# SyncE issues the transfer of v's second half in front of its wait for k's lower part

## The edit

In section s = 0 the transfer `v_copy(1)`, with its wait for the products that read the old `v_st[1]`, moves from behind the k copies and the load of w to between the q copies and the wait for k's lower part. Waits, transfers and their sizes are the same; the order on SyncE is not.

```diff
                     sp.wait_ge(q_lo_s, p + 1)
                     past(sp, sT_ps, QT * (unit(i, s) + 1))
                     q_copies(s, 0, qk0_s)
+                if s == 0 and is_turn(i):
+
+                    past(sp, o_ps, pair(i, s))
+                    v_copy(1)
+                if is_pair(p):
                     sp.wait_ge(k_lo_s, p + 1)
                     k_copies(s, 0, qk0_s)
                     if is_pair(p + 1):
                         load_wqk(p + 1)
-                if s == 0 and is_turn(i):
-
-                    past(sp, o_ps, pair(i, s))
-                    v_copy(1)
                 if is_pair(p):
                     past(sp, sT_ps, QT * (unit(i, s) + 2))
                     q_copies(s + 1, 1, qk1_s)
```

## The program it belongs to

```python
def step(carry, kv):
    o, m, l = carry
    kj, vj = kv
    s = jnp.einsum('bhnqd,bhkd->bhnqk', qb, kj) * scale
    m_new = jnp.maximum(m, s.max(axis=-1))
    p = jnp.exp(s - m_new[..., None])
    alpha = jnp.exp(m - m_new)
    l_new = alpha * l + p.sum(axis=-1)
    o_new = (alpha[..., None] * o + jnp.einsum('bhnqk,bhkd->bhnqd', p, vj)) / l_new[..., None]
    return ((o_new, m_new, l_new), None)

x = x + 0.5 * _L0_ffn_ref(_layernorm(x, axis=-1), ...)
x = x + _L0_attn_ref(_layernorm(x, axis=-1), Wq, Wk, Wv, Wo)
x = x + 0.5 * _L0_ffn_ref(_layernorm(x, axis=-1), ...)
```

## Where the time went without the edit

| what | value |
|---|---|
| time, median of 3 runs | 747.31 us (742.37 to 751.05) |
| the profiled execution: its own time / span | 753.59 us / 751.8 us |
| TensorE clock granted, mean | 0.956 |
| PE busy | 669.7 us, 89% |
| DVE busy | 511.8 us, 68% |
| ACT busy | 470.5 us, 63% |
| chain that ended last | PE 66%, DMA 10%, ACT 8%, DVE 7% |
| of it, DMA v_st<-v_next | 7% |
| v_st<-v_next, 256 KB, issue to landing | 3.3 us median (2.6 to 4.3), x32 |
| w<-w_split, 256 KB, issue to landing | 3.0 us median, x33 |
| k_hl<-qk_pair, 128 KB, issue to landing | 2.4 us median, x128 |

### One profiled run, no edit

How to read it: one execution, slowest core, us unless ns; L and a number is a source line. 1 busy time by engine, 2 the same in 40 slices (tenths; PEclk the granted TensorE clock), 3 DMA queues, 4 the chain that set the end, 5 groups by cost and what they waited for, 6 DMA issues and landing times.

```text
span 751.8 us, 12899 instructions
## 1 busy us (share of the span) xinstructions
PE 669.7 (89%) x3176; PEld 452.2 (60%) x3176; DVE 511.8 (68%) x1383; ACT 470.5 (63%) x872; POOL 183.1 (24%) x159
## 2 busy tenths in 40 slices
PE   1799947899988989899899988989898899996997
PEld 0699835555655656565565655656565554446996
DVE  7577756677757667676766867667675764276776
ACT  2333324777876778787687877878686787123332
POOL 5050002323323223223233223233222332000000
PEclk9999957999999999999999999999999999998999
DMA  7040026554747465475745657465474750000000
GB/s 229 6 169 29 0 65 153 146 155 124 191 105 209 112 168 156 116 191 140 192 127 138 180 130 206 114 166 161 114 186 114 210 136 15 1 0 1 15 14 28
DMA packets 82499, 88.54 MB, mean 118 GB/s; under 512 B 8496, under 2 KB 53552, under 8 KB 82352
## 3 DMA queue, kind: packets, MB, share of 16 engines
q1 hardware_dynamic: 79824, 87.06, 43.7%
q10 hardware_dynamic: 2656, 1.25, 0.6%
HBM read 17.50 MB, written 4.19 MB: 29 GB/s over the span
## 4 chain that ended last, share of the span: by engine, by line
PE 66%; DMA 10%; ACT 8%; DVE 7%; SPq 5%; issue 3%; ACTq 0%; POOL 0%; DVEq 0%
PE psY L958 11%; DMA v_st<-v_next 7%; PE psB L999 7%; PE psB L990 7%; PE psA L976 6%; PE psA L981 6%; PE psB L901 6%; PE psY L901 3%; PE psA L1118 3%; ACT pT L455 3%; PE psM L866 3%; PE psA L868 2%; PE psA L866 2%; PE psA L867 2%; PE psM L868 2%
## 5 line engine op out<-in xcount | busy, mean ns | idle before, releaser
L351 POOL TENSOR_TENSOR half<-e_sb 128x512 f32<-128x512 f32 x128 | 162.0, 1275 | 420.5 <-ACT e_sb L444 240.5
L738 DVE TENSOR_REDUCE bmax<-psA 128x16 f32<-128x1024 f32 x128 | 156.6, 1224 | 97.1 <-PE psA L981 96.7
L455 ACT ACTIVATE pT<-psB 128x512 f32<-128x512 f32 x256 | 151.3, 607 | 58.2 <-PE psB L999 57.3
L444 ACT ACTIVATE e_sb<-psA,dd 128x512 f32<-128x512 f32 x256 | 164.0, 707 | 6.4 <-DVE dd L742 6.0
L990 PE MATMUL psB<-q_hh,k_hl 128*128 128x512 f32 x256 | 98.1, 422 | 32.1 <-ACT pT L455 31.9
L958 PE MATMUL psY<-pT,v_st 128*64 128x512 f32 x512 | 124.3, 607 | 0.0
L730 DVE TENSOR_REDUCE bsum<-half 128x16 f32<-128x512 f32 x128 | 87.2, 681 | 42.5 <-POOL half L351 42.5
L999 PE MATMUL psB<-q_lc,k_hb 81*128 81x512 f32 x256 | 96.5, 418 | 0.6 <-ACT q_lc L500 0.4
L976 PE MATMUL psA<-k_hl,q_hh 128*128 128x512 f32 x256 | 87.3, 424 | 3.4 <-DVE xT_lo L590 1.4
L415 ACT ACTIVATE e_sb<-psA 128x512 f32<-128x512 f32 x72 | 42.6, 597 | 74.2 <-PE psA L868 72.3
L981 PE MATMUL psA<-k_hb,q_lc 65*128 65x512 f32 x256 | 84.8, 414 | 0.0
(11 more groups left out here) (127 smaller groups left out, 903.4 us busy)
## 6 DMA issues: line engine op xcount, KB each, us to landing
q_hh<-qk_pair SPq DMA_DIRECT2D x128, 128.0 KB, 2.5
k_hl<-qk_pair SPq DMA_DIRECT2D x128, 128.0 KB, 2.4
w<-w_split SPq DMA_DIRECT2D x33, 256.0 KB, 3.0
q_lc<-qk_pair SPq DMA_DIRECT2D x64, 128.0 KB, 2.4
k_hb<-qk_pair SPq DMA_DIRECT2D x64, 128.0 KB, 2.5
v_st<-v_next SPq DMA_DIRECT2D x32, 256.0 KB, 3.3
wv<-w_split SPq DMA_DIRECT2D x17, 256.0 KB, 2.9
xs_hi<-xT_hi SPq DMA_DIRECT2D x15, 256.0 KB, 2.7
```

The lines of the kernel that those rows point to most:

```text
L351: pool.tensor_tensor(half[:, g, :, :], ev[:, :, 0:BLK // 2], ev[:, :, BLK // 2:BLK], ALU.add).then_inc(half_s, 1)
L444: ins = nc.scalar.activation(e_sb[:, g, (q % 2) * S:(q % 2 + 1) * S], psA[:, q, :], ACT.Exp, bias=dd[:, k % 2, q, NBLK - 1:])
L455: nc.scalar.activation(pTs[u_k][:, k, :], psB[k % 2][:, :], ACT.Exp)\
L738: step(V.tensor_reduce(bmax_n[:, g * 2 * NBLK:(g + 1) * 2 * NBLK], psA[:, 2 * g:2 * g + 2, :].rearrange("p t (j k) -> p (t j) k", k=BLK), ...
```

## Measured

Change in run time: -5.5%.

With the change the kernel takes 705.91 us (median of 4 runs, 704.92 to 709.58) against 748.4 us before: a ratio of 0.9452, with a 95% interval of 0.9384 to 0.952. That is 42.5 us, more than twice the gain forecast. The profiled execution shrank from a span of 751.8 us to one of 704.5 us. That is 47.3 us and not 42.5: the profiled execution of the kernel before took 753.59 us, 5.2 us above the median, that of the kernel after 706.21 us, close to it.

What follows compares the result with a forecast made beforehand. The attention turn was taken as bound by a ring through all engines; 21.6 us gained less 3 to 4 us of queueing left about 18.5 us, 747.3 - 18.5 = 728.8 us. Predicted: 728.5 us, range 717 to 740 us.

Steps and rivals of the forecast that it cites:

- the wait sets the end: Section s = 0: ScalarE's wait for v's second half, 46.2 us over 15 turns; its transfer is 7% of the chain ending last.
- the transfer fits in SyncE's gap: Section s = 0: issued behind the q copies at about 398.83, v's transfer lands near 402.2, before ScalarE is free at 402.88.
- ScalarE's wait would vanish: Section s = 0: ScalarE's wait before its copy of v, about 3 us a turn, should go.
- w becomes the limit: Section s = 0: the projection of q also needs w, so w's landing limits the gain from the removed wait.
- 1.44 us a turn: Projection of q after w's issue: 5.40 us in s = 0 against 3.96 in s = 2; gain 21.6 us in 15 turns.
- v's bytes in front of the k copies and w: Section s = 0: v's 256 KB ahead add 0.2 to 0.3 us of queueing a turn, 3 to 4 us in all.
- The way to a slower kernel: v's bytes hold up k copies and w by 1.5 us or more each: about 755 us; slower by over 1%: chance 0.03.

## Looking back

### Why the prediction was right on the path and wrong on the size

The main cause of the measured 42.5 us: before, v's transfer was issued behind the first head's k copies and w's 256 KB, and ScalarE stood waiting for it, 46.2 us in 15 turns; that delay ran on into TensorE, which stood still for 30.0 us, about 2 us a turn, and then, in eight of 15 turns of the profiled execution, ran a stretch at half its clock. The change takes the wait away in full, and both follow. When ScalarE was held up to the same moment in another way, by repeating its copy of v with the new order kept, the kernel took 747.86 us, as before (ratio 1.0006, 0.9978 to 1.0034).

- That the wait sets the end, that the transfer fits in SyncE's gap in front of the k copies, and that ScalarE's wait would vanish: right. The wait went from 46.2 us to none.
- That w becomes the limit, and that 1.44 us a turn are gained, 21.6 us: this term was mis-sized. The projection of q came 2.09 us a turn earlier, 31.4 us. The 1.44 us were the difference of two single sections, and both were far from the average. From w's issue to the projection, the section s = 0 of before that was read has 5.40 us, where the 15 have 5.39 to 6.41 and 5.82 on average; the section s = 2 has 3.96 us, one of three in which TensorE's matmuls did wait for w, where the 14 have 3.71 on average and eight of them 3.50 to 3.53. After the change the 15 sections s = 0 have 3.62 us on average. 5.82 - 3.62 us, less 0.10 us by which w is issued later, are the 2.09 us, within rounding. That w is the limit was true in part: in eight of the 15 turns the projection starts later than 6.9 us, each time 0.18 to 0.19 us behind w's landing; in six it starts at 6.83 to 6.85 us, right behind TensorE's own work. TensorE is 84% of the chain.
- That v's bytes in front of the k copies and w cost 0.2 to 0.3 us a turn: about right in size, with some luck. In the sections s = 0 w took 3.40 us from issue to landing on average, 3.03 before, and the projection of q starts at 7.04 us on average where 6.83 us is the least seen. But the estimate had been taken from w's 3.96 us against a median of 3.0 us, and the first runs to the start of a matmul, the second to the landing. By the Trainium skill, "DMA: Bandwidth & Descriptors", section "Queues, rings and completion order", each DMA engine takes the descriptors of a queue in ring order; the trace agrees, as v's transfer took 3.73 us on average behind w's in these sections and 2.81 us with only the two exchanged, where the kernel took 718.37 us.
- The step that was missing: the sum had no term for TensorE's clock. Before, eight turns had a stretch at 0.50 of the clock (1.2 GHz) behind an idle time of about 2 us, and were 1.54 us longer from the projection of q on than the rest: 12.3 us. The cause is shown by two pairs of kernels that differ only in seven unused matmuls in that idle time. Added to the kernel before, they took it from 748.4 to 739.82 us; added to the changed kernel in which ScalarE makes its copy of v six times, from 747.86 to 737.33 us; and no turn was at half clock in either. The Trainium skill, "TensorE: Matmul & The Clock Gate", Part 1, has it that the default state is throttled and activity releases the throttle. The trace agrees with two levels, 0.50 and 1.00, and with a clock that falls behind idle time.
- 31.4 + 12.3 us is 43.7 us, of 44.2 us that the 15 sections s = 0 became shorter, between two executions 47.3 us apart; the medians are 42.5 us apart. Forecast were 18.5 us.
- The way to a slower kernel, that v's bytes hold up the k copies and w: it exists, but is small in this order. With the transfer moved behind the wait for k's lower part the kernel took 718.28 us, 12.4 us more than with the change: there the k copies and w are issued another 0.7 us later, the chain runs through a k copy, TensorE's matmuls wait for w nine times, and the projection of q starts 0.54 us later on average.

The clock was there to be read ahead: it was 0.956 on average before, and of two sections s = 0 of the same 70 matmuls, 33 us apart, one lasted 18.52 us and the other 16.52 us, with TensorE busy for 16.42 and 14.91 us.

What stays open: which of the turns fall to half clock. Of the kernel before, one turn with 1.75 us of idle time did, and another with 1.75 us and one with 2.14 us did not. How many of them did in the executions that were not profiled stays open too.

### What to carry to other kernels

An engine that issues transfers in a fixed order has gaps where it waits; a transfer whose own condition is already met and which somebody waits for belongs in such a gap, in front of transfers that are needed later. When a wait on the bounding chain is priced, compare whole periods with and without it over many turns, not single rows, and price TensorE's idle time twice: by its length, and by the clock that may follow it. Where the idle time can't be removed, unused matmuls in it can be worth their place: here 8.6 us of 748.

### What the hardware showed that had not been expected

- Idle time of TensorE of 1.6 to 2.2 us in turns of 17 us was enough for the clock to fall to 0.50 in 8 of 15 turns, in two kernels with different orders of transfers. With five copies of v, at 1.36 us (14 turns, and one of 0.81 us), it fell once; at 0.68 us or less it fell in none of the 45 turns of three kernels (v in front of w, and the two with added matmuls). One such stretch cost 1.54 us.
- One place in a queue of transfers, v's 256 KB exchanged with w's 256 KB, was worth 30 us (748.41 to 718.37 us): about 0.7 us of ScalarE's wait a turn by the earlier issue, about 0.9 us by the shorter way to the landing, and the clock besides, which was 1.00 from 140 to 580 us.
